# Linear attention on one core: where the numerator goes, who forms the quotient, and how far behind the product with kv runs

**Profile.** One profiled execution on the slowest core, in us unless ns is written; L12 is line 12 of the kernel. 1 busy time (PEld: TensorE's weight loads), 2 busy tenths in 40 slices (PEclk: granted clock), 3 DMA queues, 4 the chain that ended last, 5 costly groups with the idle time before them and its releaser, 6 DMA issues. The chain is left out here.

```text
span 1654.3 us, 26312 instructions
## 1 busy us (share of the span) xinstructions
PE 1457.3 (88%) x9720; PEld 1362.5 (82%) x9720; DVE 830.8 (50%) x1597; ACT 573.7 (35%) x1241; POOL 184.2 (11%) x181
## 2 busy tenths in 40 slices
PE   5799899999996989889889898569999999589766
PEld 4688899999996978888889888569999999477643
DVE  7567333131322577877877777521111110279966
ACT  2258412121212555656565555411111110201143
POOL 0001000000000121122212121000000000043303
PEclk9999999999997999999999999779999999799979
DMA  8231432132314202112022011673102000797553
GB/s 216 34 86 32 159 103 101 64 101 77 127 48 137 75 26 61 48 43 60 25 66 66 25 47 43 249 169 91 51 31 63 22 10 22 209 247 202 149 124 125
DMA packets 142230, 150.17 MB, mean 91 GB/s; under 512 B 42645, under 2 KB 125605, under 8 KB 141779
## 3 DMA queue, kind: packets, MB, share of 16 engines
q1 hardware_dynamic: 140400, 144.11, 30.8%
q0 software_dynamic: 1760, 5.12, 1.1%
HBM read 99.89 MB, written 49.31 MB: 90 GB/s over the span
## 5 line engine op out<-in xcount | busy, mean ns | idle before, releaser
L1212 ACT ACTIVATE att_feat<-att_ps_z,att_neg_max 125x256 f32<-125x256 f32 x320 | 129.9, 473 | 124.2 <-DVE att_neg_max L1308 108.4
L1308 DVE TENSOR_REDUCE att_neg_max<-att_ps_z 125x2 f32<-125x512 f32 x160 | 103.2, 685 | 37.2 <-PE att_ps_z L1425 35.7
L1614 DVE TENSOR_TENSOR sage_mid<-sage_ps_s,sage_mean 125x256 f32<-125x256 f32 x40 | 17.0, 425 | 176.2 <-ACT sage_mean L1586 174.9
L132 PE MATMUL sage_ps_p<-sage_wn_hi,turned_hi 128*125 128x256 f32 x320 | 90.6, 283 | 12.6 <-DVE sage_wn_lo L1598 12.6
L132 PE MATMUL att_ps_o<-att_qf_hi,att_kv_hi 128*128 128x250 f32 x160 | 51.2, 320 | 55.2 <-DVE att_qf_lo L1335 50.8
L1647 PE MATMUL sage_ps_a<-sage_p_hi,sage_adj 125*125 125x256 f32 x400 | 96.4, 281 | 0.0
L1649 PE MATMUL sage_ps_a<-sage_p_lo,sage_adj 125*125 125x256 f32 x400 | 96.3, 281 | 0.0
L132 PE MATMUL sage_ps_p<-graph_wide_hi,turned_hi 128*125 128x256 f32 x320 | 90.8, 284 | 4.4 <-PEq L92 2.8
L133 PE MATMUL sage_ps_p<-graph_wide_lo,turned_hi 128*125 128x256 f32 x320 | 90.6, 283 | 0.0
L133 PE MATMUL sage_ps_p<-sage_wn_lo,turned_hi 128*125 128x256 f32 x320 | 90.4, 282 | 0.0
L134 PE MATMUL sage_ps_p<-graph_wide_hi,turned_lo 128*125 128x256 f32 x320 | 90.4, 282 | 0.0
(11 more groups left out here) (272 smaller groups left out, 4511.4 us busy)
## 6 DMA issues: line engine op xcount, KB each, us to landing
sage_raw_f<-in_L_ffn_w SPq DMA_DIRECT2D x16, 512.0 KB, 4.0
adj_dram<-graph_adj SPq DMA_DIRECT2D x1, 5468.8 KB
sage_adj<-adj_dram SPq DMA_DIRECT2D x5, 1093.8 KB
att_raw_v<-v SPq DMA_DIRECT2D x8, 625.0 KB
oT_hi<-att_att_hi SPq DMA_DIRECT2D x40, 125.0 KB, 1.7
oT_lo<-att_att_lo SPq DMA_DIRECT2D x40, 125.0 KB, 1.8
turned_hi<-hT_hi SPq DMA_DIRECT2D x8, 625.0 KB
turned_lo<-hT_lo SPq DMA_DIRECT2D x8, 625.0 KB
```

The costliest lines, as they stand in the source:

```text
L132: pe.matmul(out, lh, rh, start=first, stop=False)
L1212: last = nc.scalar.activation(feat[0:M, t % 2, h * NF:(h + 1) * NF], ps_z[t % 2][0:M, h * NF:(h + 1) * NF], ACT.Exp, bias=neg_max[0:M, t % ...
L1308: nc.vector.tensor_reduce(neg_max[0:M, t % 2, :], ps_z[t % 2][0:M, :].rearrange("p (h f) -> p h f", h=2), AX_X, ALU.max, negate=True).then ...
```

**Starting point.**

| | before |
|---|---|
| median of 3 runs | 1650.72 us |
| the profiled execution's own time | 1656.06 us |
| its span in the profile | 1654.3 us |
| TensorE busy in the span | 1457.3 us (88%) |
| VectorE busy | 830.8 us (50%) |
| ScalarE busy | 573.7 us (35%) |
| Pool busy | 184.2 us (11%) |

**Computes.**

```python
def _kernel_feature_map(x, proj):
    z = jnp.einsum('bhtd,hdf->bhtf', x, proj)
    return jnp.exp(z - jnp.max(z, axis=-1, keepdims=True))
...
qkv = x @ w_qkv
q, k, v = jnp.split(qkv, 3, axis=-1)
...
q_prime = _kernel_feature_map(q, proj)
k_prime = _kernel_feature_map(k, proj)
kv = jnp.einsum('bhtf,bhtd->bhfd', k_prime, v)
k_sum = jnp.sum(k_prime, axis=2)
z = 1.0 / (jnp.einsum('bhtf,bhf->bht', q_prime, k_sum) + 1e-06)
out = jnp.einsum('bhtf,bhfd,bht->bhtd', q_prime, kv, z)
```

**Change tried.**

- Output bank: ScalarE copies numerators and denominators of a step out of `ps_o` into buffers `num` and `den` of two slots each (four operations); `o_kept` then frees the bank. VectorE only takes the reciprocal. Pool multiplies the two and splits the product.
- The high half of the key features is made on Pool, no longer on ScalarE.
- `multiply` runs two steps behind the transposes' tiles; the last tiles' transposes and the last two products of a pair go into the next pair's steps over the keys.
- The five dense units of a step are cut in two portions, three units early and the rest late.
- The loops over the pairs on all five engines are written out in full, instead of a hardware loop over the middle pairs.
- Stores, weight loads and weight splits move with them.

The diff, cut to its core:

```diff
         kv_lo = space.sb("kv_lo", [P, 4, P], F32R)
-        den = space.sb("den", [P, PAIR], F32)
+        num = space.sb("num", [P, 2, PAIR], F32)
+        den = space.sb("den", [P, 2, PAIR], F32)
...
             def split_att(hp, s):
-                pool.wait_ge(att_ready, hp * STEPS + (s + 2))
-                pool.wait_ge(att_out, hp * (32 * STEPS) + 32 * (s + 1))
-                pool.sem_inc(held, 1)
+                n = hp * STEPS + s
+                pool.wait_ge(inv_ready, n + 1)
+                if n:
+                    pool.wait_ge(att_split, n + 1)
+                nc.gpsimd.tensor_tensor(att[:, :], num[:, n % 2, :], den[:, n % 2, :], ALU.mult).then_inc(att_ready, 1)
+                pool.wait_ge(att_ready, n + 1)
+                pool.wait_ge(att_out, 32 * (n + 1))
                 nc.gpsimd.tensor_copy(att_hi[:, :], att[:, :]).then_inc(att_hi_ready, 1)
-                pool.wait_ge(att_hi_ready, hp * STEPS + (s + 1))
+                pool.wait_ge(att_hi_ready, n + 1)
                 nc.gpsimd.tensor_tensor(att_lo[:, :], att[:, :], att_hi[:, :].bitcast(F32),
                                         ALU.subtract).then_inc(att_split, 1)
 
...
-            def pair(hp, first=False, last=False, after_next=True):
-                if not first:
-                    for s in (STEPS - 2, STEPS - 1):
-                        split_att(hp - 1, s)
-                if not last:
-                    pool.wait_ge(g_done["q"], hp * CT + CT)
-                    split_w("q", hp + 1)
-                    split_v(hp + 1)
-                for s in range(STEPS - 2):
-                    split_att(hp, s)
-                if after_next:
-                    pool.wait_ge(g_done["k"], hp * CT + 2 * CT)
-                    split_w("k", hp + 2)
+            def keys_hi(hp, t):
+                pool.wait_ge(feat_ready, hp * (2 * NT) + (t + 3))
+                pool.wait_ge(kv_added, hp * NT + (t + 1))
+                nc.gpsimd.tensor_copy(k_hi[0:M, t % 2, :], feat[0:M, t % 2, :]).then_inc(k_hi_ready, 1)
...
-            pair(0, first=True)
-            with pool.Fori(1, HP - 2) as hp:
-                pair(hp)
-            pair(HP - 2, after_next=False)
-            pair(HP - 1, last=True, after_next=False)
-            for s in (STEPS - 2, STEPS - 1):
+            for hp in range(HP):
+                for s in range(STEPS):
+                    keys_hi(hp, 2 * s)
+                    keys_hi(hp, 2 * s + 1)
+                    if hp and s < 3:
+                        split_att(hp - 1, 2 + s)
+                if hp + 1 < HP:
+                    pool.wait_ge(g_done["q"], hp * CT + CT)
+                    split_w("q", hp + 1)
+                    split_v(hp + 1)
+                for s in (0, 1):
+                    split_att(hp, s)
+                if hp + 2 < HP:
+                    pool.wait_ge(g_done["k"], hp * CT + 2 * CT)
+                    split_w("k", hp + 2)
+            for s in (2, 3, 4):
                 split_att(HP - 1, s)
 
...
         @block.scalar
@@ -1203,7 +1200,7 @@
                 if i < NT:
                     act.wait_ge(k_ready, hp * NT + (t + 1))
                     if t < 2:
-                        act.wait_ge(q_turned, hp * NT + 2)
+                        act.wait_ge(q_turned, hp * NT + (t + 1))
                 else:
                     act.wait_ge(q_turned, hp * NT + (t + 1))
                     if t < 2:
@@ -1213,10 +1210,6 @@
                                                 ps_z[t % 2][0:M, h * NF:(h + 1) * NF], ACT.Exp,
                                                 bias=neg_max[0:M, t % 2, h:h + 1])
                 last.then_inc(feat_ready, 1)
-                if i < NT:
-                    act.wait_ge(feat_ready, hp * (2 * NT) + (t + 3))
-                    act.wait_ge(kv_added, hp * NT + (t + 1))
-                    nc.scalar.copy(k_hi[0:M, t % 2, :], feat[0:M, t % 2, :]).then_inc(k_hi_ready, 1)
...
             def keep_turned(hp, t):
                 act.wait_ge(q_turned, hp * NT + (t + 3))
-                s = t // 2
-                act.wait_ge(out_done, hp * STEPS + max(s, 1))
-                nc.scalar.copy(qf_hi[:, s % 2, :, half(t)], ps_t[t % 2][:, 0:4 * M].rearrange("p (c n) -> p c n", n=M)
+                n = hp * STEPS + t // 2
+                if n >= 2:
+                    act.wait_ge(out_done, n)
+                nc.scalar.copy(qf_hi[:, n % 2, :, half(t)], ps_t[t % 2][:, 0:4 * M].rearrange("p (c n) -> p c n", n=M)
                                ).then_inc(qf_hi_ready, 1)
 
-            def denominators(hp, s):
-                act.wait_ge(out_done, hp * STEPS + (s + 2))
-                nc.scalar.activation(den[0:HD, :], ps_o[HD:P, 0:PAIR], ACT.Copy, bias=EPS_Z)
-                nc.scalar.activation(den[HD:P, :], ps_o[0:HD, PAIR:2 * PAIR], ACT.Copy,
-                                     bias=EPS_Z).then_inc(den_ready, 1)
-
-            def pair(hp, first=False, last=False):
+            def keep_out(hp, s):
+
+                n = hp * STEPS + s
+                act.wait_ge(out_done, n + 2)
+                if n >= 2:
+                    act.wait_ge(att_ready, n - 1)
+                nc.scalar.copy(num[0:HD, n % 2, :], ps_o[0:HD, 0:PAIR])
+                nc.scalar.copy(num[HD:P, n % 2, :], ps_o[HD:P, PAIR:2 * PAIR])
+                nc.scalar.activation(den[0:HD, n % 2, :], ps_o[HD:P, 0:PAIR], ACT.Copy, bias=EPS_Z)
+                nc.scalar.activation(den[HD:P, n % 2, :], ps_o[0:HD, PAIR:2 * PAIR], ACT.Copy,
+                                     bias=EPS_Z).then_inc(o_kept, 1)
+
+            KEEP = {1: 0, 3: 1, 4: 2}
+
+            def pair(hp, last=False):
                 for s in range(STEPS):
+                    if hp and s < 3:
+                        keep_out(hp - 1, 2 + s)
+                    if hp and s == 0:
+                        keep_turned(hp - 1, NT - 2)
+                        keep_turned(hp - 1, NT - 1)
                     features(hp, 2 * s, 2 * s)
                     features(hp, 2 * s + 1, 2 * s + 1)
-                    for t in {1: (0,), 3: (1,), 4: (2,)}.get(s, ()):
-                        keep("q", hp, t)
-                    if s == 1 and not first:
-                        denominators(hp - 1, STEPS - 1)
+                    if s in KEEP:
+                        keep("q", hp, KEEP[s])
                 for s in range(STEPS):
+                    if s >= 3:
+                        keep_out(hp, s - 3)
                     features(hp, 2 * s, NT + 2 * s)
+                    if s:
+                        keep_turned(hp, 2 * s - 2)
+                        keep_turned(hp, 2 * s - 1)
                     features(hp, 2 * s + 1, NT + 2 * s + 1)
                     if s == 0:
                         keep_kvT(hp)
...
-                    else:
-                        if s == STEPS - 1 and not last:
+                    if s == 1:
+                        keep_kv(hp)
+                    if not last:
+                        if s == STEPS - 1:
                             act.wait_ge(z_done, hp * (2 * NT) + 2 * NT)
                             split_p(hp + 1)
-                        keep_turned(hp, 2 * s - 2)
-                        keep_turned(hp, 2 * s - 1)
-                    if not last:
-                        for t in {1: (0,), 3: (1,), 4: (2,)}.get(s, ()):
-                            keep("k", hp + 1, t)
-                    if s == 0:
-                        keep_kv(hp)
-                    else:
-                        denominators(hp, s - 1)
-                keep_turned(hp, NT - 2)
-                keep_turned(hp, NT - 1)
+                        if s in KEEP:
+                            keep("k", hp + 1, KEEP[s])
...
-            pair(0, first=True)
-            with act.Fori(1, HP - 1) as hp:
-                pair(hp)
-            pair(HP - 1, last=True)
-            denominators(HP - 1, STEPS - 1)
+            for hp in range(HP):
+                pair(hp, last=hp == HP - 1)
+            keep_out(HP - 1, 2)
+            keep_turned(HP - 1, NT - 2)
+            keep_turned(HP - 1, NT - 1)
+            keep_out(HP - 1, 3)
+            keep_out(HP - 1, 4)
...
-                s = t // 2
-                nc.vector.tensor_tensor(qf_lo[:, s % 2, :, half(t)], ps_t[t % 2][:, 0:4 * M].rearrange("p (c n) -> p c n", n=M),
-                                        qf_hi[:, s % 2, :, half(t)].bitcast(F32), ALU.subtract).then_inc(qf_ready, 1)
-
-            def divide(hp, s):
-                dve.wait_ge(den_ready, hp * STEPS + (s + 1))
-                nc.vector.reciprocal(den[:, :], den[:, :]).then_inc(inv_ready, 1)
-                dve.wait_ge(inv_ready, hp * STEPS + (s + 1))
-                dve.wait_ge(att_split, hp * STEPS + (s + 1))
-                nc.vector.tensor_tensor(att[0:HD, :], ps_o[0:HD, 0:PAIR], den[0:HD, :], ALU.mult)
-                nc.vector.tensor_tensor(att[HD:P, :], ps_o[HD:P, PAIR:2 * PAIR], den[HD:P, :],
-                                        ALU.mult).then_inc(att_ready, 1)
-
```

(161 more changed lines are left out.)

3 lines of the change are left out of this document (1 added, 2 removed).

**After the run.** The edit saved 3.1% of the run time.

The kernel after takes 1598.78 us (1597.36 to 1602.1), the kernel before 1651.31 us in the same session: a ratio of 0.9694, with an interval of 0.9674 to 0.9714, so 3.1% faster, by some 52 us. The profiled execution's own time is 1598.6 us, its span 1596.7 us.

The account below looks back on a forecast made before the run. TensorE was taken to bound the attention stage, so only its idle time could be won: 1650.7 us less 46 us of waits plus 10 us of new ones gave 1615 us, with a range of 1592 to 1650.

Parts of the forecast that it names:

- TensorE sets the pace: Attention stage: TensorE busy 36.48 of 40 us, VectorE 31.32, ScalarE 24.63; only TensorE's idle time can be won.
- some 46 us of waits: Product with kv and transposes of kv: TensorE waited 49.8 and 5.0 us there; some 46 us expected to go.
- about 10 us of new waits: Mainly the steps over the keys: new waits estimated at 1.3 us a pair, 10 us in eight pairs.
- the end of the stage: Where the graph layer's result is reloaded and the last stores share the queue: expected unchanged.
- the early freeing of the bank: Output bank: freed after four ScalarE copies instead of after the reciprocal and two products on VectorE.
- the relief of VectorE: Each step: two quotient halves of about 0.42 us leave VectorE; its 1.71 us reciprocal stays, off the bank's path.
- The lag: Product of kv and turned features: put two steps behind instead of one, with dense work on both sides.
- the way to the other side: Key steps: Pool runs behind, 2 us in each of five steps, 80 us, ending at 1685 us; chance of slower 0.13.

**Why the prediction held its range, and which steps missed.**

The main cause of the measured gain is a pair of things that need each other. First, ScalarE copies numerators and denominators out of the output bank (the PSUM bank that the product of the turned features with kv writes), so the bank no longer waits for the quotient. Second, the order of work: the high and low halves of the turned features are made ahead of ScalarE's second exponentials and of VectorE's share of the quotient, so the product no longer waits for its operand. Put into the kernel before, the new order alone took 1683.7 us (2% slower), the copies alone (with the loops over the pairs written out, as they need) 1629.0 us, both together 1606.9 us, which is 43 of the 52 us. In that last kernel one pair takes 59.9 us, where it took 65.2 us before and 60.1 us after the whole change. In what follows the middle is the seven periods from pair to pair, and the last stretch what comes from the query half of the last pair to the next stage.

- Said: TensorE sets the pace and only its idle time can be won. Right: in the middle it was busy 406.0 us before and 403.2 us after, and idle 50.4 and 17.6 us.
- Said: some 46 us of waits at the product with kv and at the transposes of kv go, about 10 us of new waits come. Near in sum, and partly by luck: the middle got 35.6 us shorter. It had only 37.0 + 2.4 = 39.4 us of these waits to lose; all went, and about 8 us came. The other 16.5 us of the kind (13.9 and 2.6) stood in the last pair. The prediction counted them among the waits, out of which its 46 us came, and yet forecast the end of the stage unchanged.
- Said: the wait goes because the product stands two steps behind its tiles (the early freeing of the bank and the relief of VectorE were named beside it). The lag as a cause failed. With the product put back to one step behind in the kernel after, the wait for the low halves was 3.3 us, not 37.0. What removed it is the order of work on ScalarE and VectorE, of which the prediction said nothing. The lag's use is another: without it the kernel after took 1618 us, since the engines' order there leaves less time at the first query step; TensorE waited 13.1 us for ScalarE's copy of kv ahead of its transposes, and when dense work was moved to cover that, 14.2 us for the features instead (1618.0 us again). In the kernel before with copies and order, no lag was needed for the same time per pair (59.9 us), so in the middle the lag makes up for what other parts of the change cost. Which of them costs it was not separated.
- Said: the bank is freed after four ScalarE copies instead of after the quotient, with no gain of its own in the sum. That was under-weighed: the new order gains only with it (1683.7 us without, 1606.9 us with the copies). With the bank held until Pool's quotient and all else as after, the kernel took 1766.4 us, and TensorE waited 107.9 us in the middle for a quotient that comes late there.
- Said: the end of the stage is unchanged. This term was mis-sized: the last stretch took 53.4 us before and 37.7 us after, and these 15.7 us are almost all that the forecast lacked (a gain of 36 us forecast, 52 measured). TensorE's waits in it fell from 20.9 to 5.3 us. Before, a late output waited for a quotient, the quotient for a product, and the product for low halves made behind the quotient before, so outputs came up to 9.5 us apart; after, they came every 3.55 us, at the pace of their stores. The copies alone brought this stretch to 47.3 us, copies and order to 44.9 us, and the whole change without the lag to 42.3 us.
- Said, as the way to the other side: Pool falls behind in the loop over the keys. It did not cost time. With the high halves of the keys back on ScalarE the kernel took 1597.3 us, which its interval does not tell from 1598.8 us.

**What to carry to other kernels.**

A wait that the profile puts down to one result can hide a second condition that comes true almost as late. Here the product needed both a free bank and its operand, VectorE made both happen, one behind the other, and putting the operand first made the bank the later of the two: the kernel got 2% slower. Before cutting the wait that is shown, ask when the other conditions of the same instruction come true, and what your cut does to them. Where an accumulator bank is read by a slow chain, copy it out first, and let the chain run late from the copies. And add up the end of a stage by itself: here it gave 15.7 of the 52 us, in the last pair alone.

**What the runs showed of the hardware.**

Long waits cost TensorE twice here. In the kernel before with only the new order of the halves (1683.7 us), stretches of the query steps read (length, busy us of PE, PEld, DVE, ACT, POOL, granted clock, DMA share, GB/s):

```profile
860.00:865.00 5.00, 3.02 (x17) 2.64 (x15) 3.93 (x6) 2.25 (x6) 0.00 (x0) 1.00 0.00 0
865.00:870.00 5.00, 5.00 (x30) 5.00 (x31) 1.38 (x2) 1.18 (x4) 1.11 (x2) 0.66 0.16 51
870.00:875.00 5.00, 3.01 (x17) 2.64 (x16) 4.01 (x6) 2.95 (x8) 0.07 (x1) 1.00 0.00 0
875.00:880.00 5.00, 5.00 (x31) 4.99 (x30) 2.28 (x4) 1.31 (x4) 1.03 (x2) 0.66 0.16 51
```

A stretch in which TensorE was busy 3.0 of 5 us is followed by one whose mean granted clock is 0.66, a mix of the full 2.4 GHz and the half 1.2 GHz. Over the seven periods from pair to pair the mean was 0.94, and the same matmuls took 427.3 us of busy time, where they took 406.0 us before at 0.99. So 21 of the 29 us by which the seven periods grew (456.4 to 485.4 us) are slower matmuls and only 8 are more idle time. With the bank held until the quotient the mean was 0.87 and the busy time 450.0 us. The Trainium skill, page "TensorE: Matmul & The Clock Gate", section "A second HAM failure mode: psum-queue depth-cycling", describes a kernel whose short idle times between groups of matmuls make the clock gate switch back and forth. The trace agrees with that: the stretches above read 1.00, 0.66, 1.00 and 0.66.

VectorE's subtraction for the keys' low halves slows when Pool works on the same tiles. It has a median of 692 to 693 ns in every run. In the kernel after, with Pool making the high halves, its mean was 825 ns (longest 1495 ns); with ScalarE making them and nothing else changed it was 693 ns (longest 744 ns). In the kernel before, where Pool has other work at that time, it was 737 ns. The Trainium skill, page "GPSIMD Engine Reference", section "Key points", says that GpSimd shares its SBUF interfaces with VectorE and contends with VectorE instructions that read two SBUF inputs, as this subtraction does; the means of 825 and 693 ns agree with that. It cost no time that shows: 1598.8 us with Pool making the halves, 1597.3 us with ScalarE.
